# The second attention's keys turned inside the first attention's last two turns

**Profile.** How to read it: one execution, slowest core, us unless ns; L and a number is a source line. 1 busy time by engine, 2 the same in 40 slices (tenths; PEclk the granted TensorE clock), 3 DMA queues, 4 the chain that set the end, 5 groups by cost and what they waited for, 6 DMA issues and landing times.

```text
span 696.0 us, 14054 instructions
## 1 busy us (share of the span) xinstructions
PE 556.7 (80%) x4162; PEld 386.6 (56%) x4162; DVE 466.3 (67%) x1380; ACT 405.0 (58%) x1092; POOL 344.5 (49%) x462
## 2 busy tenths in 40 slices
PE   5995989999999999674477866049888889869886
PEld 4885777777787777454344533035454455425554
DVE  1246477777777787654234554178999999859995
ACT  1246676876666666313323422027888888858886
POOL 3411136666566666656234655476565563234441
PEclk9998899999999999786767997558999999989999
DMA  9869992212000100088899775633222200000001
GB/s 331 305 197 221 279 323 75 80 53 73 31 26 18 45 13 12 10 236 231 248 275 286 138 109 77 136 121 98 63 81 84 84 23 13 0 1 24 30 30 38
DMA packets 57712, 78.56 MB, mean 113 GB/s; under 512 B 10851, under 2 KB 45181, under 8 KB 57536
## 3 DMA queue, kind: packets, MB, share of 16 engines
q1 hardware_dynamic: 42304, 63.18, 29.9%
q0 software_dynamic: 10752, 9.51, 7.7%
q10 hardware_dynamic: 4608, 5.26, 2.8%
HBM read 49.27 MB, written 44.38 MB: 135 GB/s over the span
## 4 chain that ended last, share of the span: by engine, by line
issue 14%; DMA 14%; DVE 13%; POOL 5%; PE 4%; ACT 2%; DVEq 1%; SPq 0%; POOLq 0%; ACTq 0%
DMA summed<-OS,SI 13%; DVE nm L1156 3%; POOL rstd L1648 1%; POOL X L1739 1%; POOL sent L1664 1%; DVE RD L1164 1%; PE PS L751 1%; PE PS L733 1%; PE PS L848 1%; ACT P L1546 1%; DVE M L1237 1%; DVE st L1313 1%; DVE OA L1165 1%; DMA NV<-summed 1%; DVE WOW L1174 1%
## 5 line engine op out<-in xcount | busy, mean ns | idle before, releaser
L1664 POOL DMA_INDIRECT sent<-XR,where x128 | 134.8, 1053 | 45.5 <-issue 39.6
L1408 ACT ACTIVATE P<-PS,nmx 128x128 f32<-128x128 f32 x256 | 91.2, 382 | 21.3 <-DVE nmx L961 21.3
L1546 ACT ACTIVATE P<-PS 128x512 f32<-128x512 f32 x128 | 72.7, 598 | 12.5 <-PE PS L751 10.8
L1713 POOL DMA_INDIRECT summed<-OS,SI x32 | 50.0, 1562 | 57.9 <-issue 24.3
L1156 DVE TENSOR_REDUCE nm<-PS 128x8 f32<-128x1024 f32 x64 | 77.7, 1215 | 1.1 <-PE PS L733 0.7
L511 PE MATMUL PS<-xnT,NV 128*128 128x128 f32 x512 | 61.3, 279 | 0.8 <-ACT xnT L1395 0.8
L562 PE MATMUL PS<-NV,MID 128*128 128x256 f32 x256 | 61.7, 386 | 0.0
L511 PEld LDWEIGHTS PS<-xnT,NV 128*128 128x128 f32 x512 | 60.1, 195 | 2.8 <-issue 1.0
L1408 ACT ACTIVATION_READ_ACCUMULATOR P<-PS,nmx 128x1 f32 x256 | 56.3, 220 | 0.0
L751 PE MATMUL PS<-WOW 120*128 120x512 bf16 x128 | 47.2, 392 | 5.4 <-ACT P L1546 2.8
L1648 POOL TENSOR_TENSOR rstd<-veps,negroot 128x1 f32<-128x1 f32 x48 | 27.8, 578 | 47.1 <-DVE veps L936 41.4
(11 more groups left out here) (238 smaller groups left out, 1251.4 us busy)
## 6 DMA issues: line engine op xcount, KB each, us to landing
NV<-summed SPq DMA_DIRECT2D x32, 256.0 KB, 3.0
sent<-XG SPq DMA_DIRECT2D x1, 5136.0 KB, 31.7
XG<-sent ACTq DMA_DIRECT2D x32, 160.5 KB, 3.4
summed<-YS SPq DMA_DIRECT2D x1, 4224.0 KB, 29.7
WOW<-wgu SPq DMA_DIRECT2D x9, 384.0 KB, 5.0
turned<-KKA SPq DMA_DIRECT2D x16, 192.0 KB, 3.4
WOW<-turned SPq DMA_DIRECT2D x16, 192.0 KB, 2.4
WOW<-fold SPq DMA_DIRECT2D x3, 992.0 KB, 14.3
```

Source lines behind the costliest of these rows:

```text
L1408: ins = nc.scalar.activation(P[:, u, h, :], bank[h // 4][:, (h % 4) * 128:(h % 4) * 128 + 128], ACT.Exp, bias=nmx[:, u, h:h + 1], accum_ou ...
L1546: nc.scalar.activation(PE1[:, kv, :], bank[4 + kv % 2], ACT.Exp, scale=SCALE1).then_inc(e_ready, 1)
L1664: nc.gpsimd.indirect_dma_start(sent, bass.IndirectOffsetOnAxis(ap=where[:, r, k:k + 1], axis=0), XR[:, r, :], None, bounds_check=E * CAP - ...
L1713: nc.gpsimd.indirect_dma_start(summed[j % 2], bass.IndirectOffsetOnAxis(ap=SI[:, j:j + 1], axis=0), OS[:, j % RING, :], None, bounds_check ...
```

**Timings so far.**

| what | value |
|---|---|
| time, median of 3 | 696.54 us |
| profiled execution: time, span | 697.8 us, 696.0 us |
| busy share PE, DVE, ACT, POOL | 80%, 67%, 58%, 49% |
| chain that ended last: issue, DMA, DVE, POOL, PE | 14%, 14%, 13%, 5%, 4% |
| of it DMA summed<-OS,SI | 13% |
| XG<-sent, x32: KB each, us to landing | 160.5, 3.4 |
| turned<-KKA, x16: KB each, us to landing | 192.0, 3.4 |
| 300 to 310 us: PE, ACT, POOL busy; DMA share | 8.69, 2.38, 6.52 us; 1.02 |
| 320 to 330 us: PE, ACT, POOL busy; DMA share | 6.30, 3.88, 7.80 us; 0.75 |
| 340 to 350 us: PE, ACT, POOL busy; DMA share | 6.03, 1.88, 0.00 us; 1.00 |

**Computes.**

```python
x = x + _L0_xattn_ref(_layernorm(x), ctx_512, ...)   # 16 heads, softmax over 128 keys
x = x + _L0_ffn_ref(_layernorm(x), ...)              # 64 experts, top 8 of them, 64 places in each
x = x + _L1_xattn_ref(_layernorm(x), ctx_512, ctx_512)
x = x + _L1_ffn_ref(_layernorm(x), ...)              # rounded weights and activations

# _L1_xattn_ref: 32 query heads, 8 key heads of 8 numbers
kh = k.reshape(B, S, KV, D).transpose(0, 2, 1, 3)
scores = jnp.einsum('bkgsd,bktd->bkgst', qh, kh) / scale
```

**Change tried.** The zeros, the spreading and the first nine keys' transposes and copies move into the first attention's last turns; `KZ` lies in three parts (in `NV`, `MID` and `OS`). GpSimd clears, ScalarE spreads all key parts and copies 13 keys, VectorE copies three (11, 13, 15). Keys 0 to 4 are turned in turn 16, 5 to 8 in turn 17, the others behind it. SyncE's stores of keys stand between its weight loads; weight rows 15 and 16 are loaded later, rows 18 to 21 wait for the last key's copy. Left out here are declarations and the new form of `parts_to` and `parts_of`.

```diff
-        KZ = MID[:, 0:B * 4 * 3 * 6 * DH // 2].bitcast(bf16).rearrange(
-            "p (b j z t d) -> p b j z t d", b=B, j=4, z=3, t=6)
+        KZW = 4 * 3 * 6 * DH // 2
+        KZ = [part.bitcast(bf16).rearrange("p (b j z t d) -> p b j z t d", j=4, z=3, t=6, d=DH)
+              for part in (NV[:, 0:7 * KZW], MID[:, 0:7 * KZW], OS[:, :, :].rearrange("p r d -> p (r d)")[:, 0:2 * KZW])]
+        KZ_rows = [(0, 7), (7, 14), (14, B)]
+        staged_by_dve = (11, 13, 15)
...
+        def staged(b):
+            n = sum(1 for r in staged_by_dve if r <= b)
+            return (kt_staged[1], n) if b in staged_by_dve else (kt_staged[0], b + 1 - n)
...
+            def keys_kept(b):
+                sp.wait_ge(*staged(b))
+                sp.dma_start(turned[b], KTS[0:KR1, b % 4, :]).then_inc(kt_stored[b % 4], 16)
...
                 if b == B - 2:
+                    keys_kept(0)
+                    keys_kept(1)
                     sp.wait_ge(pT_psum, 4 * B)
                     for r in range(12, 15):
                         weights_in(r)
+                    for k in range(2, 5):
+                        keys_kept(k)
                     sp.wait_ge(att_psum, B)
-                    for r in range(15, 18):
-                        weights_in(r)
+                    weights_in(17)
+            for b in range(5, 8):
+                keys_kept(b)
             rows_gone(B - 1)
             weights_in(11)
-            for b in range(B):
-                sp.wait_ge(kt_staged[b % 2], b // 2 + 1)
-                sp.dma_start(turned[b], KTS[0:KR1, b % 4, :]).then_inc(kt_stored[b % 4], 16)
-            sp.wait_ge(kt_psum, B)
+            for r in range(15, 17):
+                weights_in(r)
+            for b in range(8, B):
+                keys_kept(b)
             for r in range(18, NW):
                 weights_in(r)
...
+            def turn_keys(b):
+                if b == 0:
+                    pe.wait_ge(exp_ready, 2 * B)
+                    pe.wait_ge(kz_blank, 1)
+                for where, (first, end) in enumerate(KZ_rows):
+                    if first <= b < end:
+                        here = KZ[where][:, b - first]
+                        if b == first:
+                            pe.wait_ge(kz_ready, 6 * where + 6)
+                if b >= 4:
+                    pe.wait_ge(*staged(b - 4))
+                for kv in range(KV):
+                    last = nc.tensor.transpose(bank[b % 4].bitcast(bf16)[0:KR1, kv * 128:kv * 128 + 128],
+                                               here[:, kv // 2, kv % 2:kv % 2 + 2, :, :]
+                                               .rearrange("p z t d -> p (z t d)"),
+                                               identb[:, :])
+                last.then_inc(kt_psum, 1)
             def attend(b, r):
                 u = r % 2
                 ask, back, rows, route = turn_has(b, 1, -1, 2, -2)
                 filling = isinstance(b, int) and b in (-1, 0)
+                last, gone = (isinstance(b, int) and b == B), (isinstance(b, int) and b == B + 1)
                 if ask:
                     queries(b + 1, 1 - u)
                 if filling:
...
                     turn_probs(b - 1, 1 - u, 0, ask)
                 if route:
                     route_rows(b - 2, (r + 2) % 4)
+                if gone:
+                    turn_keys(5)
+                    turn_keys(6)
+                if last:
+                    turn_keys(0)
                 if ask:
                     scores(b + 1, 1 - u, 0)
                 if back:
                     turn_probs(b - 1, 1 - u, 1, ask)
+                if last:
+                    turn_keys(1)
                 if route:
                     route_logits(b - 2)
+                if gone:
+                    turn_keys(7)
+                    turn_keys(8)
                 if back:
                     contexts(b - 1, 1 - u)
+                if last:
+                    turn_keys(2)
                 if ask:
                     scores(b + 1, 1 - u, 1)
                 if route:
                     route_places(b - 2, u)
                 if back:
                     project(b - 1, 0)
+                if last:
+                    turn_keys(3)
                 if rows and not filling:
                     turn_rows(b + 2, u)
                 if back:
                     project(b - 1, 1)
+                if last:
+                    turn_keys(4)
...
+            for b in range(9, B):
+                turn_keys(b)
             pe.wait_ge(place_read, B)
             pe.wait_ge(logit_read, B)
-            pe.wait_ge(kz_ready, 7)
-            for b in range(B):
-                since(pe, kt_staged[b % 2], b // 2 - 1)
-                for kv in range(KV):
-                    last = nc.tensor.transpose(bank[b % 4].bitcast(bf16)[0:KR1, kv * 128:kv * 128 + 128],
-                                               KZ[:, b, kv // 2, kv % 2:kv % 2 + 2, :, :]
-                                               .rearrange("p z t d -> p (z t d)"),
-                                               identb[:, :])
-                last.then_inc(kt_psum, 1)
...
-            dve.wait_ge(att_psum, B)
-            dve.wait_ge(parts_ready, 1)
-            nc.vector.memset(KZ[:, :, :, 1, :, :].rearrange("p b j t d -> p (b j) (t d)"), 0.0).then_inc(kz_ready, 1)
-            for k in range(2):
-                nc.vector.tensor_copy(parts_to(0, 3, k), parts_of(0, 3, k)).then_inc(kz_ready, 1)
-            for b in range(1, B, 2):
+            dve.wait_ge(kk_ready, B)
+            for b in staged_by_dve:
                 dve.wait_ge(kt_psum, b + 1)
-                since(dve, kt_stored[b % 4], b // 4 * 16)
+                dve.wait_ge(kt_stored[b % 4], b // 4 * 16)
                 nc.vector.tensor_copy(KTS[0:KR1, b % 4, :],
                                       bank[b % 4].bitcast(bf16)[0:KR1, :]).then_inc(kt_staged[1], 1)
...
+            def spread_keys(where, pieces):
+                for part, first, last in pieces:
+                    for k in range(2):
+                        nc.scalar.copy(parts_to(where, first, last, k),
+                                       parts_of(where, part, last - first, k)).then_inc(kz_ready, 1)
+            def keys_staged(b):
+                if b == 0:
+                    act.wait_ge(kk_ready, B)
+                act.wait_ge(kt_psum, b + 1)
+                since(act, kt_stored[b % 4], b // 4 * 16)
+                nc.scalar.copy(KTS[0:KR1, b % 4, :],
+                               bank[b % 4].bitcast(bf16)[0:KR1, :]).then_inc(kt_staged[0], 1)
+            key_parts = [(0, 0, 3), (1, 3, 5), (2, 5, 6)]
             def attend(b, u):
                 ask, back, rows, routed = turn_has(b, 1, -1, 2, -2)
+                done, last, gone = [isinstance(b, int) and b == B - 1 + n for n in range(3)]
                 filling = isinstance(b, int) and b in (-1, 0)
                 if ask and not (isinstance(b, int) and b in (0, 1)):
                     queries(b + 1, 1 - u)
                 if filling:
                     rows_turned(b + 2, u)
+                if done:
+                    act.wait_ge(score_psum, 2 * B)
+                    act.wait_ge(parts_ready, 1)
+                    spread_keys(0, key_parts)
+                    spread_keys(1, key_parts[0:1])
                 if back:
                     probs_turned(b - 1, 0)
                 if routed:
                     route_turned(b - 2)
+                if last:
+                    keys_staged(0)
+                if gone:
+                    keys_staged(5)
+                    keys_staged(6)
+                if done:
+                    spread_keys(1, key_parts[1:3])
                 if back:
                     probs_turned(b - 1, 1)
+                if last:
+                    keys_staged(1)
                 if ask:
                     exps(b + 1, 1 - u, 0, 0)
                 if back:
...
                     exps(b + 1, 1 - u, 0, 1)
                 if back:
                     contexts(b - 1, 1)
+                if last:
+                    keys_staged(2)
                 if routed:
                     route_exp(b - 2, u)
+                if done:
+                    spread_keys(2, key_parts)
+                if last:
+                    keys_staged(3)
+                    keys_staged(4)
...
-            act.wait_ge(parts_ready, 1)
-            act.wait_ge(att_psum, B)
-            for part, first, last in ((1, 3, 5), (2, 5, 6)):
-                for k in range(2):
-                    nc.scalar.copy(parts_to(first, last, k), parts_of(part, last - first, k)).then_inc(kz_ready, 1)
-            for b in range(0, B, 2):
-                act.wait_ge(kt_psum, b + 1)
-                since(act, kt_stored[b % 4], b // 4 * 16)
-                nc.scalar.copy(KTS[0:KR1, b % 4, :],
-                               bank[b % 4].bitcast(bf16)[0:KR1, :]).then_inc(kt_staged[0], 1)
+            for b in range(7, B):
+                if b not in staged_by_dve:
```

(31 more changed lines are left out.)

**Predicted.** GpSimd's scatters were taken to set the new end of the handover, and the accumulating DMA the expert stage's end. Sum: 696.5 - 1 (issue) - 1.7 (landing) - 2.5 (adds) + 0.7 (transposes) = 692.0 us, range 686.5 to 698.0.

**After the run.** Slower: a run takes 0.68% more time than it did.

The changed kernel takes 700.6 us, median of 11 runs (694.19 to 704.24), against 695.25 us (692.84 to 698.05, 11 runs) for the kernel before: ratio 1.0068, 95% interval 1.0045 to 1.0092. It is slower by 0.7%, and it spreads over 10 us where the kernel before spreads over 5.

The account below looks back on a forecast made before the run.

Parts of the forecast that it names:

- the scatters hid most of the key stage and would set the new end: Handover to the experts: GpSimd's 15 back-to-back scatters, to about 336.35 us, already mostly hide some 20 us of key stage.
- the gather's issue would come 1 us earlier: Handover: with no key copy before it, the gather's issue may come up to 2.3 us earlier; 1 us counted.
- the gather would land 1.7 us sooner: Start of the experts: the gather lands in 3.4 us instead of 5.1 us among key stores and four weight rows.
- the adds of the expert stage would give 2.5 us: Expert stage: weight rows leave its start, where the chain's first three accumulating adds took over 2.87 us each; gain 2.5 us.
- the keys between the last projection's steps would cost 0.7 us on balance: Last projection: five keys' transposes and copies cost 2 to 3 us; GpSimd's idle 2.50 us absorbs most, 0.7 us remain.
- ScalarE's key parts and GpSimd's clearing fall where both wait: First attention's last turns: this added work falls where both engines wait anyway, so no time was counted for it.
- The way to the other side that was named: Last two turns: nine keys delay the last row's indices, GpSimd's backlog starts 5 us later, 699.5 us; slower had chance 0.11.

**Why the prediction was wrong.**

The prediction was 692.0 us with a range of 686.5 to 698.0 us; the kernel takes 700.6 us, against 695.25 us before. The step that failed is the gather: it was to land 1.7 us sooner after its issue, and its rows were used 3.4 us later after it.

The main cause: the change lets SyncE issue weight rows 18 to 21, 2.3 MB, ahead of the gather of the experts' rows. In both kernels SyncE comes to them only behind the store of the last key, and that store waits for the last key's copy. Before, the last copy ended at 339.84 us and the rows were issued 1.58 us behind the gather. In an ordinary execution of the changed kernel (700.49 us) the copy ended at 335.68 us and the first row was issued 2.67 us ahead of the gather; the first gathered rows were used 8.5 us after the issue instead of 5.1 us, and TensorE began the experts 3.75 us later than before (347.69 us against 343.94 us). With a wait alone that holds those four rows until the first gathers have landed, the changed kernel took 696.25 us, 4.35 us less. With weight rows 12 to 14 put behind three key stores, which made the last key copies later, the four rows were issued 0.87 us behind the gather in the traced execution, and the kernel took 696.21 us. So the loss goes when the rows come behind the gather. The other way round is less firm. With three more weight rows put behind the key stores, the keys were done 6 to 8 us earlier and all seven late rows were issued before the last scatter had landed; that kernel took 703.01 us, which four runs each don't separate from the changed kernel. And in the kernel before, an edit meant to bring the rows ahead brought them only level with the gather (695.47 us, no loss). That the changed kernel spreads from 694 to 704 us fits: SyncE's way to the rows and the scatter's landing are two chains that nothing orders, and in the fastest traced execution, 694.19 us, the gather was ahead by 0.57 us. That the whole spread is this race is argued from two traces of that kernel, not shown for each run.

Step by step:

- That the scatters hid most of the key stage and would set the new end: right as far as the gather's issue goes. The last scatter started at 335.15 and 335.85 us in two traces of the changed kernel, 335.37 us before, although the key stage had been split up.
- That the gather's issue would come 1 us earlier: not in the ordinary execution, where it came at 339.04 us against 338.70 us before. The room was taken by the scatter's landing: ScalarE's last key copy had ended at 335.5 us there, and the gather still went out only 3.9 us after the last scatter's start, against 3.3 us before.
- That the gather would land 1.7 us sooner, in 3.4 us instead of 5.1 us: this is the step that failed, in its sign. It assumed that the traffic around the gather would shrink, since key stores and "the four weight rows issued behind them" would be gone by then. But the rows had been behind the gather; moving them forward could only bring them into it. In the ordinary execution the first four gathers took 8.5 to 9.9 us to land, 9.6 us in the median, 5.1 us before. Only with the rows held did the median become 3.8 us, about what the prediction had in mind.
- That the adds of the expert stage would give 2.5 us: no. An add took 2.89 us in the ordinary execution and 2.87 us before, and the first in the chain stood at 355.60 us instead of 350.85 us. The premise was misread in part, too: of the first three adds in the chain before, two took longer than the others (8.48 and 5.61 us), and the fourth began only 1.86 us after the third.
- That the keys between the last projection's steps would cost 0.7 us on balance: the size was about right. In six traces of the changed kernel and its variants the last scatter started between 335.15 and 336.25 us, against 335.37 us before. But the way was another: the idle 2.50 us of GpSimd ahead of its run, which was to take the delay up, stayed in all of them.
- That ScalarE's key parts and GpSimd's clearing fall where both wait: true of GpSimd's own work, not of its neighbour. While the clearing ran, two of VectorE's instructions took 3.2 and 3.4 us instead of 0.22 and 0.25 us, and the indices of one row came at 283.88 us instead of 280.76 us. GpSimd's backlog of scatters hid this too.
- The way to the other side that was named was a late last row and a backlog starting 5 us later, for 699.5 us. The time came out near that, by another way: the last indices did come 3.1 and 4.9 us later in two traces, but the last scatter didn't, and putting the exponentials ahead of the key copies that held them gave 699.98 us, no gain.

With the rows held the kernel is level with the one before (ratio 1.0021, 0.9995 to 1.0046): turning the keys early gives nothing by itself that can be measured. In that trace the gather was issued at 338.69 us, before at 338.70 us. By the chain the last scatter set it: it started at 336.12 us and landed 2.48 us later, in the moment in which ScalarE's last key copy ended too. Before, ScalarE's last key copy had started 0.27 us ahead of the gather's issue, so that copy, and not the scatter, may have been what the gather waited for; what the freed copy gave, the scatter, which started 0.75 us later, may have taken back; these are one trace each. Nor was all of the key stage's time saved: it ended at 338.06 us in the fastest trace and at 335.68 us in the ordinary one, 339.84 us before. The last eight key stores now queued behind weight rows 11, 15 and 16, and ScalarE waited 7.17 us and 7.68 us for a buffer in these two traces; with these rows behind the stores the last copy started at 329.14 us.

**What to carry to other kernels.**

A stage that is hidden behind another chain may still do a service by its length: here the last key store held back a bulk load until a small, urgent gather was on its way. Before shortening such a stage, list what its end releases, and give each release that has to stay late a wait of its own. And where two chains that nothing orders meet in the DMA engines, one trace can show either outcome: look at the spread of the times before reading the trace.

**What the runs showed of the hardware.**

A bulk load on one engine's DMA queue delays a gather on another's: four gathers of 160.5 KB issued by ScalarE landed in 3.3 to 3.9 us with SyncE's four rows held back, in 5.0 to 6.5 us with the rows issued 1.58 us behind the first gather (the kernel before), and in 8.5 to 9.9 us with three of the rows issued ahead of it. The Trainium skill, page "DMA: Bandwidth & Descriptors", section "Queues, rings and completion order", says that SyncE and ScalarE each have a ring on each of the same 16 DMA engines, and that an engine goes round its rings packet by packet. The traces agree in that loads of one queue slowed the gathers of the other; the order packet by packet no run here shows. An indirect scatter can suffer as well: from the last one's start to the gather that waits for it 7.4 us passed with seven rows queued, and 3.9 us in the ordinary execution of the changed kernel; in both ScalarE had no copy left to make. The 3.9 us alone prove little, as the last scatter took up to 3.7 us where only key stores and earlier rows had been issued, and 2.48 us in the trace with the rows held.

GpSimd's clearing with zeros seems to hold VectorE. The timelines of the changed kernel's execution of 694.19 us, VectorE and then GpSimd:

```profile
279.63 3.40 DVE L1040 TENSOR_SCALAR XR<-ex,lsum 128x64 f32<-128x64 f32 x1
279.80 3.24 DVE L1062 TENSOR_TENSOR code<-code,fits 128x64 f32<-128x64 f32 x1
```

```profile
280.23 1.25 POOL L1782 MEMSET NV<- 128x1344 bf16 x1
281.38 1.25 POOL L1782 MEMSET MID<- 128x1344 bf16 x1
282.54 0.45 POOL L1782 MEMSET OS<- 128x384 bf16 x1
```

The same two instructions took 0.25 and 0.22 us before; here they end with the third clearing, at 283.0 us, and every trace of the changed kernel and its variants has the first of them at 3.27 us or more. The Trainium skill, page "SBUF — State Buffer", section "SBUF: two separate sides", describes a pair of ports that VectorE and GpSimd share under an exclusive lock, and says that the one that starts first has it for the whole instruction. It counts a VectorE instruction in only if it uses both ports for one input, or if it has two inputs in SBUF and the GpSimd instruction reads SBUF, which a clearing doesn't. The trace agrees in that one engine's instructions end with the other's, but by its records VectorE's first instruction starts 0.6 us ahead of the first clearing and is still the one that waits; GpSimd's records are rough, and whether the second instruction waits itself or only behind the first can't be told. No run here took the clearing away, so the link rests on the times that coincide.

TensorE's clock gave the added transposes back, and in some executions more. Between 300 and 312 us, about the stretch of turn 16, the windows of the kernel before and then of the changed kernel (columns: stretch, its length, PE, PEld, DVE, ACT, POOL busy us, PEclk, DMA share, GB/s):

```profile
300.00:312.00 12.00, 10.57 (x40) 6.54 (x40) 4.83 (x22) 2.38 (x5) 6.90 (x8) 0.72 1.03 297
```

```profile
300.00:312.00 12.00, 9.67 (x80) 7.50 (x79) 6.51 (x26) 6.38 (x10) 8.46 (x9) 1.00 0.88 239
```

Twice as many matmuls took less busy time, at a granted clock of 1.00 (2.4 GHz) instead of 0.72 on average. From the second-last row's addition to the last row's, 13.8 us passed before (298.14 to 311.92 us) and 12.4 us after (300.79 to 313.18 us), with five keys' transposes between. In two other traces, with the same transposes in this turn, the granted clock was 0.86 on average between 300 and 312 us (0.72 up to 306 us, 1.00 from there), and the same distance was 13.9 us (299.70 to 313.57 us, and 299.72 to 313.62 us); in three more it was 1.00 and 12.4 us. So the changed kernel has the 1.4 us only where the clock was 1.00 over the whole stretch. In the 10 us ahead of it, 290 to 300 us, TensorE was busy for 8.97 us before and 8.93 us in the changed kernel's trace above, at 0.77 and 0.67, and for 10.00 us at 0.71 in the two with 13.9 us. What raised the clock no run isolates.
